# Packing the 96-wide remainders of eight experts into six chunks of 128

### What is the reference?

```python
def _route(x2d, gate_w, num_experts, top_k):
    scores = jax.nn.softmax((x2d @ gate_w.T).astype(jnp.float32), axis=1)
    top_scores, sel = jax.lax.top_k(scores, top_k)
...
def _grouped_swiglu(xr, w1, w2, w3, eid):
    out = jnp.zeros((xr.shape[0], w2.shape[-1]), dtype=xr.dtype)
    for e in range(w1.shape[0]):
        xe = jnp.where((eid == e)[:, None], xr, 0.0)
        h = jax.nn.silu(xe @ w1[e]) * (xe @ w3[e])
        out = out + h @ w2[e]
    return out
...
x = x + gb * _L0_ffn_ref(h, L0_ffn_gate_w, L0_ffn_w1, L0_ffn_w2, L0_ffn_w3)
```

### What does the change do?

The first 64 columns of two experts' remainders form one chunk of 128, and the last 32 of four experts form another: six packed chunks in place of eight of 96. The up-projections of a packed chunk are written piece by piece into their own partitions with a tile position, 4 matmuls for a pair chunk and 8 for a four chunk. A half has 11 units in place of 12. Every unit's tanh, gate and down-projection covers 128 partitions. The wait of the second half's expert inputs, the place of the second half's router weights and the places of two transposes of the second attention's weights move with the unit count.

```diff
         dve.scalar_tensor_tensor(x, self.tail_ps[h][0][:, 0:P], self.k.mod[:, 0, 2:3], x, ALU.mult, ALU.add).then_inc(self.x_done, 1)
 
 
+def whole(e, fc):
+
+    return None, [(e, P * fc, P, 0)]
+
+
+def packed_pair(e, at):
+    return at, [(e, WHOLE0, 64, 0), (e + 1, WHOLE0, 64, 64)]
+
+
+def packed_four(e, at):
+    return at, [(e + i, WHOLE0 + 64, 32, 32 * i) for i in range(4)]
+
+
 class Experts0:
 
 
 
-    UNITS = [u for e in range(0, E0, 2) for u in (((e, 0), (e, 1)), ((e + 1, 0), (e + 1, 1)), ((e, 2), (e + 1, 2)))]
-    NU = len(UNITS)
+    UNITS = [(whole(e, 0), whole(e, 1)) for e in range(4)] + [(packed_pair(0, 0), packed_pair(2, 1))]
+    UNITS += [(whole(e, 0), whole(e, 1)) for e in range(4, 8)]
+    UNITS += [(packed_pair(4, 2), packed_pair(6, 3)), (packed_four(0, 4), packed_four(4, 5))]
+    NU, PACKED = len(UNITS), 6
+    XE_AT, W_AT = {0: 0, 5: 1}, {0: 0, 2: 1, 5: 2, 7: 3}
     UPS, SLOTS, DOWN = 3, 4, 2
 
     def __init__(self, k, norms):
         self.k, self.norms = k, norms
         self.r = Router(k, "r0", E0, renormalised=False)
         self.gate_w = k.sb("gate_w", [P, E0])
-        self.w, self.w_last = k.e0_place.a.rearrange("p (e n) -> p e n", e=E0), k.sb("e0_w2_last", [F0 % P, E0, P])
+        self.w, self.w_last = k.e0_place.a.rearrange("p (e n) -> p e n", e=E0), k.sb("e0_w2_last", [P, self.PACKED, P])
         later = Place(k.qk_place)
         later.take([P, PAIRS, L])
         self.xe = later.take([P, E0, P])
...
     def dve_xe(self, dve, h, part):
         dve.wait_ge(self.comb_wide, 2 * h + part + 1)
 
-        since(dve, self.up_done, self.NU * (h - 1) + self.NU // 2 * (part + 1))
+        since(dve, self.up_done, self.NU * h)
         x = self.k.h[:, tokens(h)]
         dve.tensor_tensor(self.xe[:, 4 * part:4 * part + 4, :], x.unsqueeze(1).broadcast_to([P, 4, P]),
                           self.wide_ps.rearrange("p (e t) -> p e t", e=4), ALU.mult).then_inc(self.xe_ready, 1)
 
-    def rows(self, u):
-        return min(P, F0 - P * self.UNITS[u][0][1])
-
     def up_place(self, h, u):
 
-        return self.a_ps[(self.NU * h + u) % self.UPS].rearrange("p (j a t) -> p j a t", j=2, a=2)[0:self.rows(u)]
+        return self.a_ps[(self.NU * h + u) % self.UPS].rearrange("p (j a t) -> p j a t", j=2, a=2)
 
     def pe_up(self, pe, h, u):
-        n, at = self.rows(u), self.NU * h + u
-        if u % (self.NU // 2) == 0:
-            pe.wait_ge(self.xe_ready, 2 * h + u // (self.NU // 2) + 1)
-        if h == 0 and u % 3 == 0:
-            pe.wait_ge(self.w_loaded[u // 3], 16)
+        at = self.NU * h + u
+        if u in self.XE_AT:
+            pe.wait_ge(self.xe_ready, 2 * h + self.XE_AT[u] + 1)
+        if h == 0 and u in self.W_AT:
+            pe.wait_ge(self.w_loaded[self.W_AT[u]], 16)
         since(pe, self.g_ready, at + 1 - self.UPS)
-        for j, (e, fc) in enumerate(self.UNITS[u]):
+        for j, (_, pieces) in enumerate(self.UNITS[u]):
             for a in range(2):
-                c0 = F0 * a + P * fc
-                mm = pe.matmul(self.up_place(h, u)[:, j, a, :], self.w[:, e, c0:c0 + n], self.xe[:, e, :], start=True,
-                               stop=True)
+                for e, col, n, to in pieces:
+                    c0 = F0 * a + col
+                    mm = pe.matmul(self.up_place(h, u)[to:to + n, j, a, :], self.w[:, e, c0:c0 + n], self.xe[:, e, :],
+                                   start=True, stop=True, skip_group_check=True, tile_position=(0, to))
         mm.then_inc(self.up_done, 1)
 
     def act_tanh(self, act, h, u):
...
         at = self.NU * h + u
         act.wait_ge(self.up_done, at + 1)
         since(act, self.linear_done, at - 1)
-        act.activation(self.tanh[0:self.rows(u), at % 2], self.up_place(h, u)[:, :, 0, :], ACT.Tanh, scale=0.5)\
+        act.activation(self.tanh[:, at % 2], self.up_place(h, u)[:, :, 0, :], ACT.Tanh, scale=0.5)\
            .then_inc(self.tanh_done, 1)
 
     def dve_gate(self, dve, h, u):
-        n, at = self.rows(u), self.NU * h + u
+        at = self.NU * h + u
         a = self.up_place(h, u)
         dve.wait_ge(self.tanh_done, at + 1)
         since(dve, self.g_ready, at - 1)
-        dve.scalar_tensor_tensor(self.linear[0:n, at % 2], self.tanh[0:n, at % 2], 1.0, a[:, :, 0, :], ALU.add, ALU.mult)\
+        dve.scalar_tensor_tensor(self.linear[:, at % 2], self.tanh[:, at % 2], 1.0, a[:, :, 0, :], ALU.add, ALU.mult)\
            .then_inc(self.linear_done, 1)
         dve.wait_ge(self.linear_done, at + 1)
         since(dve, self.down_done, at + 1 - self.SLOTS)
-        dve.scalar_tensor_tensor(self.g[0:n, at % self.SLOTS], self.linear[0:n, at % 2], 0.5, a[:, :, 1, :], ALU.mult, ALU.mult)\
+        dve.scalar_tensor_tensor(self.g[:, at % self.SLOTS], self.linear[:, at % 2], 0.5, a[:, :, 1, :], ALU.mult, ALU.mult)\
            .then_inc(self.g_ready, 1)
 
     def pe_down(self, pe, h, u):
-        n, at = self.rows(u), self.NU * h + u
+        at = self.NU * h + u
         pe.wait_ge(self.g_ready, at + 1)
         if u == 0:
             since(pe, self.x_done, h)
-        for j, (e, fc) in enumerate(self.UNITS[u]):
-            c0 = 2 * F0 + P * fc
-            w = self.w[:, e, c0:c0 + P] if n == P else self.w_last[:, e, :]
-            mm = pe.matmul(self.y_ps[:, 0:P], w, self.g[0:n, at % self.SLOTS, j, :], start=(u + j == 0),
+        for j, (at_last, pieces) in enumerate(self.UNITS[u]):
+            e, col, _, _ = pieces[0]
+            w = self.w[:, e, 2 * F0 + col:2 * F0 + col + P] if at_last is None else self.w_last[:, at_last, :]
+            mm = pe.matmul(self.y_ps[:, 0:P], w, self.g[:, at % self.SLOTS, j, :], start=(u + j == 0),
                            stop=(u == self.NU - 1 and j == 1))
         mm.then_inc(self.down_done, 1)
 
...
     TAIL_EVEN, TAIL_ODD = (0, 1, 2, 2), (0, 1, 2, 2)
     TAIL_HEADS = 4
 
-    A1_SCORES, A1_EXPS = (5, 7, 8, 10), (6, 8, 10)
+    A1_SCORES, A1_EXPS, A1_TURNS = (5, 7, 8, 10), (6, 8, 10), (9, 10)
 
     @block.sync
     def _(sp):
...
             e0.act_tanh(act, 1, u)
             if u in A1_EXPS:
                 a1.act_exps(act, 0, A1_EXPS.index(u))
-            if u - 4 in A1_SCORES:
-                a1.act_turned(act, 0, A1_SCORES.index(u - 4))
+            if u in A1_TURNS:
+                a1.act_turned(act, 0, A1_TURNS.index(u))
         a1.act_exps(act, 0, a1.NB[0] - 1)
         a1.act_turned(act, 0, a1.NB[0] - 2)
         a1.act_turned(act, 0, a1.NB[0] - 1)
...
             for g in range(GROUPS // 2):
                 if TAIL_WEIGHTS[g] == u:
                     a0.dve_weights(dve, GROUPS // 2 + g)
-            if u == TAIL_HEADS + 6:
+            if u == TAIL_HEADS + 5:
                 e0.r.weights(dve, 1)
             if TAIL_ODD[2] == u:
 
...
                 e0.pe_up(pe, 1, u)
             if u >= e0.DOWN:
                 e0.pe_down(pe, 1, u - e0.DOWN)
-            if u - 4 in A1_SCORES:
-                a1.pe_turn(pe, 0, A1_SCORES.index(u - 4))
+            if u in A1_TURNS:
+                a1.pe_turn(pe, 0, A1_TURNS.index(u))
             if u == 0:
                 e0.pe_wide(pe, 1, 1)
                 pe.wait_ge(e0.r.logits_read, 2)
...
 
 
 EVEN_FIRST = np.concatenate([np.arange(0, P, 2), np.arange(1, P, 2)])
+
+
+def packed_rows(w):
+    pairs = [np.concatenate([w[e, 0:64], w[e + 1, 0:64]], 0) for e in range(0, E0, 2)]
+    fours = [np.concatenate([w[e + i, 64:96] for i in range(4)], 0) for e in range(0, E0, 4)]
+    return np.stack(pairs + fours, 1)
 
 
 def laid_out(i):
...
         "mlp_w": np.concatenate([w1a, w1b, w2], 1),
         "gate_w": a["L0_ffn_gate_w"].T[ch],
         "e0_w": np.concatenate([a["L0_ffn_w1"].transpose(1, 0, 2)[ch], a["L0_ffn_w3"].transpose(1, 0, 2)[ch], e0_w2], 2),
-        "e0_last": w2_all[:, WHOLE0:].transpose(1, 0, 2),
+        "e0_last": packed_rows(w2_all[:, WHOLE0:]),
         "a1_w": np.concatenate([m.reshape(P, -1) for m in a1_w], 1),
         "pars": np.concatenate([lg, lb, l2, b1, rw, rb], 2),
         "e1_w": np.concatenate([a["L1_ffn_w1"].transpose(2, 0, 1, 3)[ch], e1_w2], 3),
```

### What does the profiler show before the change?

How to read it: one execution, slowest core, us unless ns; L and a number is a source line. 1 busy time by engine, 2 the same in 40 slices (tenths; PEclk the granted TensorE clock), 3 DMA queues, 4 the chain that set the end, 5 groups by cost and what they waited for, 6 DMA issues and landing times.

```text
span 253.7 us, 5542 instructions; the slowest of 8 cores (250.1 to 253.7 us)
## 1 busy us (share of the span) xinstructions
PE 235.7 (93%) x1902; PEld 205.6 (81%) x1902; DVE 150.5 (59%) x643; ACT 130.2 (51%) x396; POOL 70.4 (28%) x128
## 2 busy tenths in 40 slices
PE   3799999787999899999999999999899999999995
PEld 2797887554668666899999988878798999999994
DVE  0447357668765586955978775796455444445432
ACT  2508323486547748611222674687445655565563
POOL 2043312311100030300310222145036564366432
PEclk9999979999999999999999999999999999999999
DMA  6996999920600003999700000000000000000000
GB/s 134 249 291 164 196 201 254 361 105 3 259 5 3 0 0 127 271 283 341 311 0 3 0 1 3 1 3 3 3 0 0 3 0 4 0 3 1 3 10 12
DMA packets 7899, 22.88 MB, mean 90 GB/s; under 512 B 608, under 2 KB 5216, under 8 KB 7232
## 3 DMA queue, kind: packets, MB, share of 16 engines
q1 hardware_dynamic: 7296, 20.71, 28.7%
q10 hardware_dynamic: 576, 1.82, 2.5%
HBM read 19.26 MB, written 0.13 MB: 76 GB/s over the span
## 4 chain that ended last, share of the span: by engine, by line
PE 71%; DVE 8%; DMA 7%; issue 5%; ACT 5%; POOL 1%; POOLq 0%; DVEq 0%; ACTq 0%
PE bank L1139 11%; PE bank L1165 10%; PE bank L757 8%; PE bank L543 6%; DMA e_w<-in_dist 5%; PE bank L424 4%; PE bank L559 3%; PE bank L789 3%; PE bank L124 3%; DMA own<-in_own 3%; PE bank L515 2%; PE bank L663 2%; PE bank L1035 2%; PE bank L155 2%; PE bank L455 2%
## 5 line engine op out<-in xcount | busy, mean ns | idle before, releaser
L1149 ACT ACTIVATE scores<-bank,pars 128x128 f32<-128x128 f32 x128 | 36.5, 370 | 21.8 <-PE bank L1139 21.7
L1139 PE MATMUL bank<-scores,e_w 128*128 128x128 f32 x256 | 34.6, 278 | 0.0
L1165 PE MATMUL bank<-scores,e_w 128*128 128x128 f32 x256 | 33.9, 276 | 0.0
L179 POOL TENSOR_TENSOR rstd<-var_plus_eps,neg_half 128x1 f32<-128x1 f32 x16 | 8.9, 554 | 81.7 <-DVE var_plus_eps L174 81.7
L1139 PEld LDWEIGHTS bank<-scores,e_w 128*128 128x128 f32 x256 | 31.1, 192 | 0.5 <-POOL scores L1119 0.2
L1165 PEld LDWEIGHTS bank<-scores,e_w 128*128 128x128 f32 x256 | 31.0, 192 | 0.0
L757 PE MATMUL bank<-qk,e_w 128*128 128x128 f32 (+1 forms) x192 | 26.0, 278 | 0.0
L1188 DVE SCALAR_TENSOR_TENSOR scores<-bank,pars,scores 128x128 f32<-128x128 f32 x32 | 11.2, 350 | 21.4 <-PE bank L1165 17.5
L757 PEld LDWEIGHTS bank<-qk,e_w 128*128 128x128 f32 (+1 forms) x192 | 22.9, 182 | 0.7 <-issue 0.3
L543 PE MATMUL bank<-e_w,mlp_w 128*128 128x256 f32 (+4 forms) x88 | 21.4, 367 | 1.1 <-issue 0.5
L766 ACT ACTIVATE rope_parts<-bank 128x256 f32<-128x256 f32 (+1 forms) x24 | 9.1, 379 | 25.3 <-PE bank L757 20.5
(11 more groups left out here) (163 smaller groups left out, 475.4 us busy)
## 6 DMA issues: line engine op xcount, KB each, us to landing
e_w<-in_e_w SPq DMA_DIRECT2D x4, 2048.0 KB, 20.8
e_w<-in_e_w SPq DMA_DIRECT2D x4, 960.0 KB, 14.0
e_w<-in_w_qk SPq DMA_DIRECT2D x4, 512.0 KB, 14.3
e_w<-kerple_shifted SPq DMA_DIRECT2D x2, 1024.0 KB, 16.0
a_w<-in_a_w SPq DMA_DIRECT2D x1, 1041.0 KB, 6.8
e_w<-kerple_shifted SPq DMA_DIRECT2D x2, 512.0 KB, 7.8
e_w<-in_wmod ACTq DMA_DIRECT2D x2, 384.0 KB, 10.2
e_w<-in_dist ACTq DMA_DIRECT2D x1, 756.0 KB, 11.5
```

What stands on the lines that cost most here:

```text
L1139: mm = pe.matmul(self.h_ps[g % self.UPS][:, P * fc:P * fc + P], self.w[:, i // HALVES, e, P * fc:P * fc + P], self.xe[:, g % self.XS, :], ...
L1149: op = act.activation(self.hid[:, g % self.HS, fc, :], self.h_ps[g % self.UPS][:, P * fc:P * fc + P], ACT.Gelu, bias=self.par(i // HALVES, ...
L1165: mm = pe.matmul(self.y_ps[g % 2][:, 0:P], self.w[:, i // HALVES, e, F1 + P * fc:F1 + P * fc + P], self.hid[:, g % self.HS, fc, :], start= ...
```

### How long did it take before?

| | |
|---|---|
| time, median of 3 runs | 254.69 us (254.57 to 256.2) |
| profiled execution, its own time | 255.6 us |
| span of its slowest core / of all cores | 253.7 us / 250.1 to 253.7 us |
| PE busy (TensorE matmul) | 235.7 us, 93% |
| DVE busy (VectorE) | 150.5 us, 59% |
| ACT busy (ScalarE) | 130.2 us, 51% |
| POOL busy (GpSimd) | 70.4 us, 28% |
| chain that ended last | PE 71%, of it L757 8% and L789 3% of the span |

### Did it help?

Run time stayed within half a per cent, up by 0.43%.

| | before | after |
|---|---|---|
| median of 20 runs | 254.81 us | 255.77 us |
| ratio to before | | 1.0043 (95% interval 1.0029 to 1.0057), about 1.1 us slower |
| spans of the cores in the profiled execution | 250.1 to 253.7 us | 250.2 to 254.0 us |
| up-projection and down-projection lines | L757, L789 | L771, L803 |

A forecast was written before the change was run, and what follows sets the result against it. The prediction took TensorE to bound the kernel around the change. It summed 0.2 + 0.3 + a share of 1 us for better overlap to about 0.9 us saved, giving 253.8 us, range 252.2 to 255.4 us.

The forecast's parts named there:

- In the first half even that gain is capped.: First half: the 0.1 us saved per half is capped by the 5.2 us from router logits to expert inputs; nearly nothing freed.
- In the second half a score product moves behind the last up-projection ...; that and one gate pass less give some 0.3 us, and better overlap up to 1 us more.: Second half: score product goes where TensorE waited for the gate, one gate pass goes: 0.3 us; better overlap up to 1 us.
- way to 256.0 us: Strongest slower case, 256.0 us: router weights ahead of unit 9's gate hold VectorE, then TensorE; second score batch's transpose awaits GpSimd.
- The four unit issues 32 records ..., so 2.0 us.: Up-projection of the packed-four unit: 32 records on 32-column pieces, sized from the later heads product's 16 in 1.00 us: 2.0 us.
- the case "about 1 us": Packed-four unit's up-projection: if four column groups in rotation overlap better than two, it falls to about 1 us, an estimate.
- the 0.1 us per half that was summed: TensorE's work in each half: 5.3 us removed with four 96-wide units, 5.2 us added with three packed ones, 0.1 us less.
- The pair unit: Up-projection of a packed-pair unit: 16 records on 64-column pieces, from the values product's 64 in 3.64 us: 0.91 us.

### Why was the prediction wrong: the second half's gain hid behind a wait that the new order made?

Forecast was 253.8 us from 254.7 us, about 0.9 us faster; measured was a ratio of 1.0043 (1.0029 to 1.0057), about 1.1 us slower. The time lay just outside the range of 252.2 to 255.4 us and within the 1% that was given 0.82.

The main cause of the measured outcome: TensorE's work fell by 2.1 us (busy 235.7 to 233.6 us), and none of it reached the end, because TensorE waits for other engines at the end of both halves. Both stretches that should have shrunk kept their lengths, 7.39 us from the second half's router logits to the next layer's first mean and 22.77 us from there to the second half's mean, on all 8 cores, while TensorE gained a wait of 0.9 us in each. What the change adds outside these stretches, 0.32 us at the first packed unit and 0.26 us at the end, did reach the end.

- **"In the first half even that gain is capped."** Right, though the sum still counted 0.1 us for this half. The chain from the second half's router logits over GpSimd's power (1.67 us, the exponential of the router's softmax) to the next expert inputs holds the stretch at 7.39 us with 12 units and with 11. With VectorE's wait for that power taken away the changed kernel took 6.42 us there and the kernel before 7.25 us: 0.83 us of saved work lies behind the chain.
- **"In the second half a score product moves behind the last up-projection ...; that and one gate pass less give some 0.3 us, and better overlap up to 1 us more."** This step failed: the stretch gave nothing. The forecast took it as bound by TensorE, from 22.23 busy of 22.80 us. That was nearly so before the change. TensorE's busy time there did fall by 0.83 us, but the change also put the transpose of the second batch of attention weights one unit earlier, ahead of that score product. There it waits 0.86 us until GpSimd has normalised its share of these weights (done at 148.84 us, VectorE's share at 148.11 us), and since TensorE takes its instructions in order, the score product, its mask, the last down-projections and the residual wait too. With the transpose moved behind the down-projections, and nothing else, the stretch took 21.28 us and the kernel 0.9986 of the time before (0.9955 to 1.0017). The forecast named this wait, as part of its way to 256.0 us, and gave it too little weight. That the measured time is near 256.0 us is in part luck: the other part of that way, the router weights holding VectorE and then TensorE, added nothing to its stretch, and the wait itself only took back what was saved.
- **"The four unit issues 32 records ..., so 2.0 us."** Mis-sized: they took 1.01 us. The row it was read from alternates two column groups; here four rotate, and a record costs about 32 ns instead of 62. The forecast had this as the case "about 1 us". So TensorE's work fell by more than the 0.1 us per half that was summed. The Trainium skill, TensorEngine Tiling (Array Packing), section "When to Use Tiling", has 32 columns as the case for fourfold column tiling; this trace agrees, with 32 records of such pieces in 1.01 us where 8 records of full width take 0.89 us.
- **A term was left out: passing into and out of the packed form.** The pair unit, 16 records of 64-column pieces, was put at 0.91 us, from the average of a long row of such records. In place it took 1.02 us, where a whole unit takes 0.89, and the four records of whole matmuls behind it took 0.64 instead of 0.45 us. With the same chunks projected by whole matmuls the 0.33 us at the first packed unit were gone. The later packed units pay it too, inside stretches that wait anyway.
- **A term that could not be read from the diff: the end.** VectorE's last weighing starts 0.53 instead of 0.27 us behind the instruction ahead of it. Four tiny instructions put early into its program, which restore its length, brought 0.27 us back. That the length ahead of it sets the gap is shown; the mechanism is not. The Trainium skill, Runtime: NRT & Kernel Launch, section "Instruction fetch mechanics", says that instructions are refilled in blocks and that crossing a boundary is mostly hidden. No run here shows a refill at that place.

The lengthened stretches make 0.63 us of the 1.1 us (interval 0.7 to 1.5). The cause of the rest, some 0.5 us, stays open. As far as the runs show, it lies outside the cores' spans: the time exceeds the span of the slowest core by 1.9 us in the profiled execution before and by 2.9 us in the one after, and by a median of 2.1 and 2.8 us over 25 and 20 executions. The first 76 us, up to the first value product, show no difference in their median (76.42 and 76.37 us).

### What carries over to other kernels?

Before you count saved work, name the instruction at which the stage ends and what releases it: an engine that is busy for 97% of a stage (22.23 of 22.80 us here) can be one wait away from not binding it, and what is saved beyond that point only lengthens the wait. When a change removes steps from a software pipeline, everything that was placed by step number moves closer to its producer; on an engine that runs in order, put what may have to wait behind what is ready. Cut the traces of both kernels at common instructions, core by core: here the stages agree within 0.1 us, while the total time could not separate 0.3 us. Compare the longest span with the total time too: the two need not grow by the same amount.

### What did the runs show of the hardware?

- Four column groups of 32 in rotation: 32 float32 records in 1.01 us, 32 ns each, against 62 ns with two groups of 32 and 111 ns at full width. A unit of two chunks put together from four pieces each took 1.01 us, a whole unit 0.89 us.
- Whole matmuls right behind a run of column-group ones took 0.64 instead of 0.45 us for four records, whether the run had 16 or 32 records. The run of 16 itself took 1.02 us where a whole unit takes 0.89.
- The time can grow outside the cores' spans: it exceeds the longest span by a median of 2.8 us in the changed kernel and 2.1 us in the kernel before. The cause is open.
- The place of an instruction in an engine's program can cost 0.26 us on the critical path: the same two VectorE instructions stood 0.27, 0.53 and, with the program padded by four, again 0.27 us apart, on all 8 cores each.
- The kernel with whole up-projections in the packed chunks was slower in time than any other (ratio 1.0105, 4 executions), although on undisturbed cores its stretch between the two value products was 0.33 us shorter than in the changed kernel and those behind it were equal within 0.02 us: on two cores of the profiled execution the granted clock was 0.93 between 125 and 175 us. It was not tried why.
